# Loads of the residual input moved from SyncE's to GpSimd's DMA queue, and one reciprocal of four columns split into four, in a two-layer transformer kernel

## The chip, the cores and the metric

The kernel runs on the 8 cores of one Trainium2 chip. Each core works on one sequence of the batch of eight (4096 tokens of 1024 features), with no exchange between cores. The time is that of the slowest core, in microseconds (us); smaller is better. A core has five engines with in-order instruction queues: TensorE (PE, whose weight loads are told apart as PEld), VectorE (DVE), ScalarE (ACT), GpSimd (POOL) and SyncE (SP). SyncE and GpSimd issue the DMA transfers here, and 16 DMA engines carry them out.

## The reference

Two layers, each attention and feed-forward with the residual added and a layer norm behind it. Of the set-up of inputs and of the arithmetic of attention only the calls are kept:

```python
x = _layernorm(x + _L0_attn_ref(x, L0_attn_Wq, L0_attn_Wk, L0_attn_Wv, L0_attn_Wo, L0_attn_bo))
x = _layernorm(x + _L0_ffn_ref(x, L0_ffn_rail_maker, L0_ffn_rail_up_proj, L0_ffn_w_cproj))
x = _layernorm(x + _L1_attn_ref(x, L1_attn_W_qkv, L1_attn_b_qkv))
x = _layernorm(x + _L1_ffn_ref(x, L1_ffn_kernel, L1_ffn_bias, L1_ffn_a, L1_ffn_b))
# attention, 16 heads of 64: softmax(q k^T / 8) v; layer 0 then multiplies by Wo and adds bo
# L0 ffn: gelu(rail_up(rail_maker(x))) @ w_cproj.T, 16384 hidden features
# L1 ffn: x @ int4_quantised(kernel) + bias + (x @ a) @ b
```

## The kernel before, in words

**The scheduler.** The program is a list of steps that `Sched.step` records in the order of the code. Each step belongs to one engine, and each engine runs its own steps in that order. `Sched.emit` puts a semaphore wait ahead of a step wherever a step on another engine, or a transfer, wrote what it reads or still uses what it writes. Transfers are steps too: `S.dma(queue, out, in)` puts one on the queue of SyncE (`"sync"`) or of GpSimd (`"gpsimd"`); all of them have line 145. A queue has at most eight transfers in flight: a transfer also waits for the one eight places before it in its queue. A waiting transfer holds everything behind it in its queue.

**The four stages.** They run one after the other with a barrier between them. Internal copies of the activations pass through DRAM: X in float32 and XBF in bfloat16.

- Layer 0's attention (`build_l0attn`, names l0a): projections into DRAM, then attention by head pairs and query groups of 512, then a tail, "phase D", that goes over the 4096 rows in 8 spans of 512. `onorm` (line 632) divides a head's sums by the softmax denominators: one reciprocal of four columns, 128x4, then four multiplications. It reads one of the PSUM banks M0 to M3, of which two consecutive query groups use different pairs, and its result goes out through one staging tile.
- The tail of layer 0's attention, per span: four loads of X tiles (`l0a_xsp`, 128x1024 each, 512 KB, two sets of buffers) and eight transposed loads of the attention output (`l0a_otf`, two sets), both on SyncE; bias additions on VectorE (line 665); four groups of 16 matmuls with Wo on TensorE, in two PSUM banks by turns (line 677); their accumulation on VectorE (line 685); then `emit_ln`.
- `emit_ln` (line 178) sums each tile on VectorE (line 186) and its squares on ScalarE, works out the statistics of the whole span, normalises tile by tile on VectorE (line 216), and stores each tile twice on POOL, as float32 and as bfloat16: eight stores for a span of four tiles.
- Behind this tail the block matrix of layer 0's feed-forward is built (names gm), not touched by the change.
- Layer 0's feed-forward (`build_l0ffn`, l0f): 8 spans of 512 rows, each in four groups of 32 hidden blocks. SyncE loads X tiles (`l0f_xsp`, two sets), eight transposed activations (`l0f_xT`), and for each group 32 transposed weight tiles (`l0f_wt`, one set, 1024 in all). TensorE and ScalarE make the 32 hidden blocks (lines 1155 and 1160), then TensorE multiplies them with the weights in four row groups (line 1174), each accumulated into an X tile by VectorE (line 1183); after the fourth group `emit_ln`.
- Layer 1's attention (`build_l1attn`, l1a): as layer 0's, without Wo. Its tail loads for each of the four tiles of a span an X tile (`l1a_xsp`, two sets) and a tile of the attention output (`l1a_ocl`, one set) in turn on SyncE, adds them (line 966) and calls `emit_ln`.
- Layer 1's feed-forward (`build_l1ffn`, l1f): the 4 MB kernel is loaded and quantised, then 4 spans of 1024 rows with one set of eight X tiles (`l1f_xsp`) and one set of eight transposed activations (`l1f_xT`). On VectorE the bias additions (line 338) come first, then the casts of the low-rank products (line 357), for which TensorE's main matmuls (line 369) wait; then accumulation (line 382) and `emit_ln` with 16 stores.

The order of the code sets what stands behind what: in each span the X loads are recorded first, and the eight or sixteen stores last.

Of the kernel before, what the change touches and what calls it, by code (L numbers as in the profile page):

```python
# [15 lines left out]
P = 128  # L16
# [210 lines left out]
def build_l1ffn(S, nc, E, aps, ps, pre="l1f", dbg=None):  # L227
# [14 lines left out]
    xsp = [E(nc.sbuf_tensor(f"{pre}_xsp{i}", [P, D], F32)) for i in range(TPS)]  # L242
# [84 lines left out]
    for sp in range(NSP):  # L327
        r0 = sp * SPAN
        xk = [(f"{pre}xsp", i) for i in range(TPS)]
        xtk = [(f"{pre}xT", c) for c in range(NF)]  # L330
        for i in range(TPS):
            S.dma("sync", xsp[i][:], aps["X"][r0 + i * P: r0 + (i + 1) * P, :],
                  writes=[xk[i]], reads=[], tag=f"ldx_{sp}_{i}")
# [115 lines left out]
def build_l0attn(S, nc, E, aps, ps, pre="l0a", dbg=None):  # L449
# [56 lines left out]
    for qg in range(NQG):  # L506
        r0 = qg * QG
# [59 lines left out]
    for p in range(NPAIR):  # L567
# [14 lines left out]
        for qg in range(NQG):  # L582
# [44 lines left out]
            for hl in range(2):  # L627
# [4 lines left out]
                def onorm(e, om=om):  # L632
                    lview = om[:, 0:260].rearrange("p (c g) -> p c g", g=65)[:, :, 64:65]
                    S.bz(e, e.reciprocal(rq[:, 0:4], lview))
                    for c in range(4):
                        ins = e.tensor_scalar(ocst[:, c * 64:(c + 1) * 64],
                                              om[:, c * 65: c * 65 + 64],
                                              rq[:, c:c + 1], None, ALU.mult)
                    return ins
# [12 lines left out]
    for sp in range(NQG):  # L652
        r0 = sp * QG
# [4 lines left out]
        for i in range(4):  # L658
            S.dma("sync", xspb[i][:], aps["X"][r0 + i * P: r0 + (i + 1) * P, :],
                  writes=[xk[i]], tag=f"D_ldx_{sp}_{i}")  # L660
# [59 lines left out]
def build_l1attn(S, nc, E, aps, ps, pre="l1a", dbg=None):  # L720
# [150 lines left out]
    for p in range(NPAIR):  # L871
# [14 lines left out]
        for qg in range(NQG):  # L886
# [44 lines left out]
            for hl in range(2):  # L931
# [4 lines left out]
                def onorm(e, om=om):  # L936
                    lview = om[:, 0:260].rearrange("p (c g) -> p c g", g=65)[:, :, 64:65]
                    S.bz(e, e.reciprocal(rq[:, 0:4], lview))
                    for c in range(4):
                        ins = e.tensor_scalar(ocst[:, c * 64:(c + 1) * 64],  # L940
                                              om[:, c * 65: c * 65 + 64],
                                              rq[:, c:c + 1], None, ALU.mult)
                    return ins
# [12 lines left out]
    for sp in range(NQG):  # L956
# [4 lines left out]
        for i in range(4):  # L961
            S.dma("sync", xspb[i][:], aps["X"][r0 + i * P: r0 + (i + 1) * P, :],
                  writes=[xk[i]], tag=f"D_ldx_{sp}_{i}")
# [122 lines left out]
def build_l0ffn(S, nc, E, aps, ps, pre="l0f", dbg=None):  # L1086
# [44 lines left out]
    for sp in range(NSP):  # L1131
# [5 lines left out]
        for i in range(4):  # L1137
            S.dma("sync", xspb[i][:], aps["X"][r0 + i * P: r0 + (i + 1) * P, :],
                  writes=[xk[i]], tag=f"F_ldx_{sp}_{i}")
# [294 lines left out]
```

How the kernel before makes its waits and increments, by code:

```python
            def body(e, mine=mine, eng_name=eng_name):  # L103
                waited = {}
                self._cur_eng = eng_name
                for st in mine:
                    for d in sorted(st["deps"]):
                        kind = st["deps"][d]
                        ds = steps[d]
                        if ds["mark"] is None:
                            continue
                        if not self._dep_needs_sync(ds, st, kind):
                            continue
                        key, v = ds["mark"]
                        if waited.get(key, 0) >= v:
                            continue
                        e.wait_ge(sems[key], v)
                        waited[key] = v
                    if st["dma"]:
                        tk, tv = st["throttle"]
                        if tv > 0 and waited.get(tk, 0) < tv:
                            e.wait_ge(sems[tk], tv)
                            waited[tk] = tv
                    instr = st["fn"](e)
                    if st["mark"] is not None:
                        key = st["mark"][0]
                        instr.then_inc(sems[key], 16 if st["dma"] else 1)
# [3 lines left out]
    def bz(self, e, instr):  # L131
        en = self._cur_eng
        self._bcnt[en] += 1
        instr.then_inc(self._bsem[en], 1)
        e.wait_ge(self._bsem[en], self._bcnt[en])
        return instr
```

## Time and profile before

| | us |
|---|---|
| median of 2 runs (10548.51 to 10587.61) | 10568.06 |
| the profiled execution | 10502.35 |
| its span, slowest of 8 cores (10324.6 to 10500.8) | 10500.8 |
| busy in the span: PE / ACT / DVE / POOL | 7320.4 / 4946.7 / 1408.3 / 914.7 |

The span is the time from the first to the last instruction on the slowest core, core 4, and all rows below are of that core, in us from the start of the span. In it, layer 0's attention with its tail lasts until about 3500, the building of the block matrix until 3826, layer 0's feed-forward until 6780, layer 1's attention with its tail until 10016 and layer 1's feed-forward to the end. Register, branch and DMA-issuing work does not count as busy, except that POOL's issues of transfers show as its instructions. A row of SPq is the issue of a transfer, or of several that follow each other, in SyncE's queue.

### The profile page before, as it was taken

To read this page: it belongs to the slowest core of one execution; us is meant where nothing else is said; L and a number is where in the kernel's file an instruction comes from. 1 tells how busy PE (TensorE), PEld (TensorE's weight loads), DVE (VectorE), ACT (ScalarE), POOL (GpSimd) and SP (SyncE) were. 2 spreads that over 40 slices of the span, in tenths; PEclk is the share of its full clock that TensorE was granted. 3 is DMA by queue.
4 is the path that set the end of the run, shared out by engine and by line. 5 is a ranking of instruction groups with operands and counts; after the bars stand their busy time and mean duration, and the time that the engine had idled before them with its cause. 6 is when DMAs were issued, how large, how long until landed. Compare 5 with 4: busy or idle time off the path is not lost.

```text
span 10500.8 us, 165290 instructions; the slowest of 8 cores (10324.6 to 10500.8 us)
## 1 busy us (share of the span) xinstructions
PE 7320.4 (70%) x57504; PEld 3503.2 (33%) x57832; DVE 1408.3 (13%) x3295; ACT 4946.7 (47%) x5833; POOL 914.7 (9%) x1596
## 2 busy tenths in 40 slices
PE   0087777778886338888888888766777888888333
PEld 0044444444442113333333333233344444444111
DVE  0032000000003310000000000043200000000343
ACT  0002999888884002222222222111488888888511
POOL 0043000000000320000000000033100000000101
PEclk9998888777767557788888888798777766776566
DMA  9922000000004336566566656511100000000544
GB/s 108 119 72 72 18 18 17 18 5 17 25 5 114 93 64 106 101 109 109 104 118 116 109 109 120 112 56 51 47 21 20 22 20 8 21 23 8 185 130 120
DMA packets 1557066, 711.54 MB, mean 68 GB/s; under 512 B 1467682, under 2 KB 1468349, under 8 KB 1550303
## 3 DMA queue, kind: packets, MB, share of 16 engines
q1 hardware_dynamic: 1463744, 463.24, 22.3%
q0 software_dynamic: 92512, 237.70, 11.1%
q8 instruction: 483, 7.91, 0.3%
q14 instruction: 327, 2.68, 0.1%
HBM read 259.79 MB, written 229.11 MB: 47 GB/s over the span
## 4 chain that ended last, share of the span: by engine, by line
PE 41%; ACT 20%; SPq 14%; issue 8%; DMA 8%; another core or an unknown queue 4%; DVE 3%; POOL 0%; ACTq 0%; DVEq 0%; POOLq 0%
SPq L145 14%; ACT l0a_pt L621 10%; ACT l1a_pt L925 10%; PE ps_spb L1174 6%; PE ps_spa L1174 6%; PE ps_m L899 5%; PE ps_m L595 5%; PE ps_spb L614 3%; PE ps_spa L918 3%; PE ps_spb L918 2%; DMA l0a_vd<-l0a_vst 2%; PE ps_spb L815 2%; PE ps_spa L614 2%; DMA gm_rup<-RUP 1%
## 5 line engine op out<-in xcount | busy, mean ns | idle before, releaser
L1160 ACT ACTIVATE l0f_hc<-ps_m 128x512 bf16<-128x512 f32 x1024 | 573.4, 596 | 1720.8 <-PE ps_m L1155 1638.4
L899 PE MATMUL ps_m<-l1a_v,l1a_pt 128*128 128x65 bf16 x16384 | 1032.4, 217 | 442.8 <-ACT l1a_pt L925 420.0
L595 PE MATMUL ps_m<-l0a_v,l0a_pt 128*128 128x65 bf16 x16384 | 975.8, 210 | 498.9 <-ACT l0a_pt L621 481.1
L899 PEld LDWEIGHTS ps_m<-l1a_v,l1a_pt 128*128 128x128 bf16 x16384 | 798.5, 112 | 1197.5 <-issue 1197.5
L1174 PE MATMUL ps_spa<-l0f_wt,l0f_hc 128*128 128x512 bf16 x4014 | 1029.2, 419 | 199.3 <-DMA l0f_wt<-g_wcpb 188.9
L925 ACT ACTIVATE l1a_pt<-ps_spa 128x1024 bf16<-128x1024 f32 x1024 | 1048.2, 1024 | 235.1 <-PE ps_spa L920 202.1
L595 PEld LDWEIGHTS ps_m<-l0a_v,l0a_pt 128*128 128x128 bf16 x16384 | 753.6, 108 | 1196.5 <-issue 1196.5
L621 ACT ACTIVATE l0a_pt<-ps_spa 128x1024 bf16<-128x1024 f32 x1024 | 1048.0, 1023 | 182.2 <-PE ps_spa L616 143.4
L925 ACT ACTIVATE l1a_pt<-ps_spb 128x1024 bf16<-128x1024 f32 x1024 | 1046.2, 1022 | 70.7 <-PE ps_spb L920 37.5
L621 ACT ACTIVATE l0a_pt<-ps_spb 128x1024 bf16<-128x1024 f32 x1024 | 1045.9, 1021 | 71.3 <-PE ps_spb L616 49.8
L1174 PE MATMUL ps_spb<-l0f_wt,l0f_hc 128*128 128x512 bf16 x4014 | 924.1, 389 | 4.9
L1155 PE MATMUL ps_m<-l0f_xT,l0f_mz 128*128 128x512 bf16 x1003 | 513.1, 538 | 294.6 <-ACT l0f_hc L1160 239.4
L1174 PEld LDWEIGHTS ps_spa<-l0f_wt,l0f_hc 128*128 128x128 bf16 x4096 | 427.4, 106 | 796.3 <-issue 462.1
L1174 PEld LDWEIGHTS ps_spb<-l0f_wt,l0f_hc 128*128 128x128 bf16 x4096 | 409.0, 100 | 509.8 <-issue 114.4
L920 PE MATMUL ps_spa<-l1a_qt,l1a_kt 64*128 64x512 bf16 x1024 | 515.4, 503 | 0.0
L918 PE MATMUL ps_spa<-l1a_qt,l1a_kt 64*128 64x512 bf16 x1024 | 513.5, 501 | 0.0
L920 PE MATMUL ps_spb<-l1a_qt,l1a_kt 64*128 64x512 bf16 x1024 | 510.5, 499 | 0.0
L918 PE MATMUL ps_spb<-l1a_qt,l1a_kt 64*128 64x512 bf16 x1024 | 509.0, 497 | 0.0
L525 PE MATMUL ps_spa<-l0a_xT,l0a_wq 128*128 128x512 bf16 x484 | 133.3, 415 | 503.8 <-DMA l0a_xT<-XBF 499.4
L616 PE MATMUL ps_spa<-l0a_qt,l0a_kt 64*128 64x512 bf16 x1024 | 482.4, 471 | 0.0
L614 PE MATMUL ps_spa<-l0a_qt,l0a_kt 64*128 64x512 bf16 x1024 | 481.2, 470 | 0.0
L616 PE MATMUL ps_spb<-l0a_qt,l0a_kt 64*128 64x512 bf16 x1024 | 478.8, 468 | 0.0
(195 smaller groups left out, 5776.5 us busy)
## 6 DMA issues: line engine op xcount, KB each, us to landing
g_wcpb<-WCP POOLq DMA_DIRECT2D x8, 4096.0 KB, 175.0
l0a_xsp<-X SPq DMA_DIRECT2D x32, 512.0 KB, 8.2
X<-l0a_xsp POOLq DMA_DIRECT2D x32, 512.0 KB, 6.4
l0f_xsp<-X SPq DMA_DIRECT2D x32, 512.0 KB, 5.7
l0f_wt<-g_wcpb SPq DMA_TRANSPOSE x1024, 4.3
X<-l0f_xsp POOLq DMA_DIRECT2D x32, 512.0 KB, 12.2
l1a_ocd<-l1a_ocst POOLq DMA_DIRECT2D x128, 128.0 KB, 2.4
l1a_xsp<-X SPq DMA_DIRECT2D x32, 512.0 KB, 8.2
```

Source lines behind the costliest of these rows:

```text
L145: return self.step(q, lambda e: e.dma_start(out=out, in_=in_, **kw), reads=list(reads) + extra, writes=writes, dma=True, tag=tag)
L595: last = e.matmul(OH[hl][:, c * 65:(c + 1) * 65], ptb[:, hl * 512 + c * P: hl * 512 + (c + 1) * P], vb[:, j * 160 + hl * 80: j * 160 + hl ...
L614: e.matmul(SP[:, 0:512], kb[0:64, j * P:(j + 1) * P], qb[0:64, q0:q0 + QG], start=True, stop=True)
L616: return e.matmul(SP[:, 512:1024], kb[64:128, j * P:(j + 1) * P], qb[64:128, q0:q0 + QG], start=True, stop=True)
L621: S.step("scalar", lambda e, SP=SP, ptb=ptb: e.activation(ptb[:], SP[:], AF.Exp, scale=0.125), reads=spk, writes=[ptk], tag=f"C_exp_{p}_{q ...
L899: last = e.matmul(OH[hl][:, c * 65:(c + 1) * 65], ptb[:, hl * 512 + c * P: hl * 512 + (c + 1) * P], vb[:, j * 160 + hl * 80: j * 160 + hl ...
L918: e.matmul(SP[:, 0:512], kb[0:64, j * P:(j + 1) * P], qb[0:64, q0:q0 + QG], start=True, stop=True)
L920: return e.matmul(SP[:, 512:1024], kb[64:128, j * P:(j + 1) * P], qb[64:128, q0:q0 + QG], start=True, stop=True)
L925: S.step("scalar", lambda e, SP=SP, ptb=ptb: e.activation(ptb[:], SP[:], AF.Exp, scale=0.125), reads=spk, writes=[ptk], tag=f"C_exp_{p}_{q ...
L1155: S.step("tensor", lambda e, c=c, fc=fc, zp=zp, xTsb=xTsb: e.matmul(zp[:], mz[:, c * P:(c + 1) * P], xTsb[fc][:], start=True, stop=True), ...
L1160: S.step("scalar", lambda e, i=i, zp=zp: e.activation(hc[i][:], zp[:], AF.Gelu), reads=[zk], writes=[(f"{pre}hc", i)], tag=f"F_g_{sp}_{sup ...
L1174: last = e.matmul(ps[:, eh * 512:eh * 512 + 512], hc[i][:, tc * P:(tc + 1) * P], wts[i][:, eh * 512:eh * 512 + 512], start=(i == 0), stop= ...
```

## The change

Two edits, each at several places. The loads of X tiles, 32 in each stage and 128 in all, go to GpSimd's queue instead of SyncE's. The reciprocal in `onorm`, in both attention stages, is taken column by column, each followed by the multiplication that uses it; `S.bz` adds a semaphore wait between the two.

```diff
@@ build_l1ffn
         for i in range(TPS):
-            S.dma("sync", xsp[i][:], aps["X"][r0 + i * P: r0 + (i + 1) * P, :],
+            S.dma("gpsimd", xsp[i][:], aps["X"][r0 + i * P: r0 + (i + 1) * P, :],
                   writes=[xk[i]], reads=[], tag=f"ldx_{sp}_{i}")
@@ build_l0attn and build_l1attn, onorm
-                    lview = om[:, 0:260].rearrange("p (c g) -> p c g", g=65)[:, :, 64:65]
-                    S.bz(e, e.reciprocal(rq[:, 0:4], lview))
                     for c in range(4):
+                        S.bz(e, e.reciprocal(rq[:, c:c + 1],
+                                             om[:, c * 65 + 64: c * 65 + 65]))
                         ins = e.tensor_scalar(ocst[:, c * 64:(c + 1) * 64],
@@ tails of build_l0attn and build_l1attn, and build_l0ffn (tag F_ldx)
-            S.dma("sync", xspb[i][:], aps["X"][r0 + i * P: r0 + (i + 1) * P, :],
+            S.dma("gpsimd", xspb[i][:], aps["X"][r0 + i * P: r0 + (i + 1) * P, :],
                   writes=[xk[i]], tag=f"D_ldx_{sp}_{i}")
```

POOL's queue in the tail of layer 0's attention, between span 0 and span 1; X1 and X1B are the float32 and bfloat16 outputs, the first number of an X tile is its set of buffers and the second its place in the span, and + marks what the change adds:

```order
 L145 DMA X1<-l0a_xsp0_3 128x1024
 L145 DMA X1B<-l0a_xsp0_3 128x1024
+L145 DMA l0a_xsp1_0<-X 128x1024
+L145 DMA l0a_xsp1_1<-X 128x1024
+L145 DMA l0a_xsp1_2<-X 128x1024
+L145 DMA l0a_xsp1_3<-X 128x1024
 L145 DMA X1<-l0a_xsp1_0 128x1024
 L145 DMA X1B<-l0a_xsp1_0 128x1024
```

The loads of span 1 stand behind the last stores of span 0 and ahead of the first of span 1; the other spans, layer 1's tail and layer 0's feed-forward have the same pattern.

SyncE's queue in layer 1's feed-forward, all four spans, with - for what stood there before:

```order
-L145 DMA l1f_xsp<-X 128x1024 x8
-L145 DMA_TRANSPOSE l1f_xT<-X3B 128x1024 x8
-L145 DMA l1f_xsp<-X 128x1024 x8
-L145 DMA_TRANSPOSE l1f_xT<-X3B 128x1024 x8
-L145 DMA l1f_xsp<-X 128x1024 x8
-L145 DMA_TRANSPOSE l1f_xT<-X3B 128x1024 x8
-L145 DMA l1f_xsp<-X 128x1024 x8
-L145 DMA_TRANSPOSE l1f_xT<-X3B 128x1024 x8
+L145 DMA_TRANSPOSE l1f_xT<-X3B 128x1024 x32
```

The eight X loads of each span no longer stand ahead of the transposed loads. On TensorE and ScalarE no instruction moves.

## Rows read from the trace of the kernel before

**Rows 1.** Stretches: the second attention tail (stretch, length, busy us by engine, clock, DMA share, GB/s)
```profile
9830.00:10010.00 180.00, 0.00 (x0) 0.00 (x0) 106.09 (x144) 49.52 (x144) 38.49 (x64) 0.50 1.00 314
```

**Rows 2.** One tile's instructions: normalisations of X (min/median/max ns, first and last start us)
```profile
L216 DVE TENSOR_SCALAR l0a_xsp<-l0a_xsp,l0a_lnstat x32: 803/808/815, 3290.9 to 3494.3; 128x1024 f32<-128x1024 f32 x32
...
L216 DVE TENSOR_SCALAR l1a_xsp<-l1a_xsp,l1a_lnstat x32: 805/808/816, 9850.8 to 10004.3; 128x1024 f32<-128x1024 f32 x32
```

**Rows 3.** Order of time, first attention tail: start, us, engine, line, operation, names, [idle before]
```profile
3290.86 2.98 DVE L216 TENSOR_SCALAR l0a_xsp<-l0a_xsp,l0a_lnstat 128x1024 f32<-128x1024 f32 x4 [0.70 <-ACT l0a_lnstat L210]
...
3292.29 0.94 POOL L145 DMA_DIRECT2D X<-l0a_xsp  x1 [38.43 <-DVE l0a_xsp L216]
...
3293.76 4.62 DVE L665 TENSOR_TENSOR l0a_xsp<-l0a_xsp,l0a_bobc 128x1024 f32<-128x1024 f32 x4
...
3309.03 1.22 DVE L685 TENSOR_TENSOR l0a_xsp<-l0a_xsp,ps_spb 128x1024 f32<-128x1024 f32 x1 [2.23 <-PE ps_spb L677]
...
3317.23 2.98 DVE L216 TENSOR_SCALAR l0a_xsp<-l0a_xsp,l0a_lnstat 128x1024 f32<-128x1024 f32 x4 [0.70 <-ACT l0a_lnstat L210]
...
3329.35 6.32 PE L677 MATMUL ps_spa<-l0a_wo,l0a_otf 128*128 128x512 bf16 x16 [20.43 <-DMA l0a_otf<-l0a_ocd]
```

**Rows 4.** The chain that ended last, at the end of the second attention tail: start, us
```profile
10007.86 8.57 DMA X3B<-l1a_xsp
```

**Rows 5.** DMA issues, layer 1's feed-forward: names, queue, KB each, median us to landing
```profile
l1f_ksb<-KER SPq DMA_DIRECT2D x1, 4096.0 KB, 13.6
...
l1f_abf<-Aw POOLq DMA_DIRECT2D x1, 32.0 KB, 15.8
```

**Rows 6.** One tile's landings: X tiles of layer 0's feed-forward
```profile
DMA to landing us min/median/max: 3.4/10.5/18.6
```

**Rows 7.** Order of time on DVE, layer 0's feed-forward: first and last span boundary, pauses
```profile
4250.25 1.22 DVE L1183 TENSOR_TENSOR l0f_xsp<-l0f_xsp,ps_spb 128x1024 f32<-128x1024 f32 x1 [15.58 <-PE ps_spb L1174]
...
4305.92 1.22 DVE L1183 TENSOR_TENSOR l0f_xsp<-l0f_xsp,ps_spa 128x1024 f32<-128x1024 f32 x1 [43.21 <-PE ps_spa L1174]
...
4347.36 1.22 DVE L1183 TENSOR_TENSOR l0f_xsp<-l0f_xsp,ps_spb 128x1024 f32<-128x1024 f32 x1 [12.59 <-PE ps_spb L1174]
...
4395.15 1.22 DVE L1183 TENSOR_TENSOR l0f_xsp<-l0f_xsp,ps_spa 128x1024 f32<-128x1024 f32 x1 [46.56 <-PE ps_spa L1174]
...
6398.65 1.22 DVE L1183 TENSOR_TENSOR l0f_xsp<-l0f_xsp,ps_spb 128x1024 f32<-128x1024 f32 x1 [12.59 <-PE ps_spb L1174]
...
6456.41 1.22 DVE L1183 TENSOR_TENSOR l0f_xsp<-l0f_xsp,ps_spa 128x1024 f32<-128x1024 f32 x1 [45.00 <-PE ps_spa L1174]
...
6497.85 1.22 DVE L1183 TENSOR_TENSOR l0f_xsp<-l0f_xsp,ps_spb 128x1024 f32<-128x1024 f32 x1 [12.59 <-PE ps_spb L1174]
...
6537.96 1.22 DVE L1183 TENSOR_TENSOR l0f_xsp<-l0f_xsp,ps_spa 128x1024 f32<-128x1024 f32 x1 [38.88 <-PE ps_spa L1174]
```

**Rows 8.** Order of time in SyncE's queue, around the first span boundary of that stage
```profile
4189.26 2.07 SPq L145 DMA_DIRECT2D l0f_xsp<-X  x4
...
4268.13 9.81 SPq L145 DMA_TRANSPOSE l0f_wt<-g_wcpb  x1
```

**Rows 9.** Stretches: 20 us at that boundary, after the stores' issue
```profile
4261.00:4281.00 20.00, 14.73 (x28) 2.91 (x28) 1.71 (x3) 15.30 (x29) 4.80 (x8) 0.50 1.11 217
```

**Rows 10.** Order of time, layer 1's feed-forward, spans 0 and 1
```profile
10094.61 0.67 DVE L357 CAST l1f_t<-ps_m 16x512 bf16<-16x512 f32 x1
...
10100.31 3.19 PE L369 MATMUL ps_spa<-l1f_kq,l1f_xT 128*128 128x512 bf16 x7 [1.31 <-DVE l1f_t L357]
...
10148.92 5.87 DVE L216 TENSOR_SCALAR l1f_xsp<-l1f_xsp,l1f_lnstat 128x1024 f32<-128x1024 f32 x8 [0.71 <-ACT l1f_lnstat L210]
...
10206.20 3.19 PE L369 MATMUL ps_spa<-l1f_kq,l1f_xT 128*128 128x512 bf16 x7 [1.31 <-DVE l1f_t L357]
```

**Rows 11.** Order of time on DVE: the last query group of layer 0's attention
```profile
3246.88 0.18 DVE L634 RECIPROCAL l0a_rq<-ps_m 128x4 f32<-128x4 f32 x1 [31.38 <-PE ps_m L595]
...
3247.52 0.86 DVE L636 TENSOR_SCALAR l0a_ocst<-ps_m,l0a_rq 128x64 bf16<-128x64 f32 x4 [0.46 <-DVE l0a_rq L634]
```

More of the change, by code:

```diff
@@ L936, in onorm @@
                 def onorm(e, om=om):
-                    lview = om[:, 0:260].rearrange("p (c g) -> p c g", g=65)[:, :, 64:65]
-                    S.bz(e, e.reciprocal(rq[:, 0:4], lview))
                     for c in range(4):
+                        S.bz(e, e.reciprocal(rq[:, c:c + 1],
+                                             om[:, c * 65 + 64: c * 65 + 65]))
                         ins = e.tensor_scalar(ocst[:, c * 64:(c + 1) * 64],
@@ L961, in build_l1attn @@
         for i in range(4):
-            S.dma("sync", xspb[i][:], aps["X"][r0 + i * P: r0 + (i + 1) * P, :],
+            S.dma("gpsimd", xspb[i][:], aps["X"][r0 + i * P: r0 + (i + 1) * P, :],
                   writes=[xk[i]], tag=f"D_ldx_{sp}_{i}")
@@ L1137, in build_l0ffn @@
         for i in range(4):
-            S.dma("sync", xspb[i][:], aps["X"][r0 + i * P: r0 + (i + 1) * P, :],
+            S.dma("gpsimd", xspb[i][:], aps["X"][r0 + i * P: r0 + (i + 1) * P, :],
                   writes=[xk[i]], tag=f"F_ldx_{sp}_{i}")
```

## The prediction

> **What bounds the kernel now.** I read the stages first, each by the unit that has no idle time there. Nine tenths of the span are projections, attention and feed-forward work that the change hardly enters. It enters the tails: the stages that add the residual input X, normalise and store. The second attention tail keeps the 16 DMA engines busy all the time, at 314 GB/s [rows 1]. The length of these two tails is the distance from one span's normalisation to the next: the first of eight spans starts normalising at 3290.9 and the last tile of the eighth at 3494.3, which is 2.2 us after its span's first (3 of 4 steps in 2.98 us, [rows 3]), so seven periods take 201.2 us, 28.7 each; in the second tail 151.3 us, 21.6 each [rows 2].
>
> Then the order of time in the first tail [rows 3]. VectorE's normalisation starts at 3290.86 (call it N), the bias adds to the next X tiles follow at 3293.76 with no wait (four in 4.62 us, 1.16 each), because X is there already; the last accumulation starts at 3309.03 and the next normalisation 8.2 us after it, at 3317.23: a period of 26.4. The following period is longer: in SyncE's queue the X loads, which wait for the stores of the buffer that they fill, stand ahead of the transposed loads; these land late, and TensorE idles 20.43 us for them.
>
> In layer 0's feed-forward I read the starts of the accumulations: from a span's last to the next span's first 55.7 us pass at the first boundary and 57.8 at the last of the seven (mean 56.7); between two groups inside a span 47.8 (4347.36 to 4395.15) and, near the end, 40.1 (mean of all 24 such pauses 44.7) [rows 7]. The difference of 12.0 us falls where the stores are: one weight transpose holds SyncE for 9.81 us [rows 8], and the DMA engines are full [rows 9]. The X loads for the next span went out at 4189, in the matmul phase [rows 8], and cost nothing.
>
> **What the loads wait for now.** The POOL queue is in order, and the loads of span s+1 stand behind the eight stores of span s. So they are issued once normalisation s is over, whatever the buffers. Their second limit, eight transfers in flight per queue, lets the first load go when the first of these stores has landed, which is earlier. The first store is issued 1.43 us after N [rows 3]. With nothing beside them, eight stores have all landed 14.3 us after N: the last span's N is 10004.3-2.2, and its last store lands at 10007.86+8.57 [rows 2, 4]. A lone transfer takes 3.4 us [rows 6], so the stores follow each other at (14.3-1.4-3.4)/7 = 1.36 us. A load of 512 KB after a first: the 4 MB load takes 13.6 [rows 5], so (13.6-3.4)/7 = 1.46 us, 5.8 for a span's four. I take it that they run after the stores in the same queue: the fourth load lands at N+20.1.
>
> **First attention tail: +80 us.** The fourth bias add started at N+2.9+3*1.16 = N+6.4 and now starts at N+20.1, 13.7 later; all behind it (two accumulations, two matmul groups that wait for their banks, statistics) is unchanged, so the period is 26.4+13.7 = 40.1. In it the transposed loads are never late, since nothing stands ahead of them on SyncE: that relief is counted, as I set 40.1 against the mean of 28.7: 7 x 11.4 = 80. Bounds: +50 if loads and stores share the engines and land at N+16; +110 if half speed.
>
> **Second attention tail: +47 us.** Here the last addition of a span starts when the fourth load lands, N+20.1, and the next normalisation, as in the first tail, 8.2 later: 28.3 against 21.6, 7 x 6.7 = 47. The other operand's loads remain on SyncE, are issued after the previous additions and land while VectorE normalises. Bounds: 0, if the bytes alone set this stage, and +75.
>
> **Layer 0's feed-forward: +46-2 us.** The loads leave the matmul phase and fall behind the stores, where weight transposes end the wait. Eight stores (8 x 1.36 = 10.9 us of transfer) lengthen the boundary by 12.0; 5.8 us of loads in the same proportion by 6.4; seven boundaries, 46 (bounds 0 and 84, the latter the price of the stores once more). X itself is late for nobody: VectorE stands idle 43.21 us ahead of the first accumulation [rows 7]. At the stage's start SyncE issues four loads less, 2.07 us [rows 8] (0 to 5 with what they hold up).
>
> **Layer 1's feed-forward: -40+7 us.** Here SyncE's eight X loads wait one by one for the stores of the single buffer, and only then come the transposed loads. Span 1's matmuls start 57.3 us after the normalisation (10148.92 to 10206.20) [rows 10]. Afterwards the transposed loads go when the last matmul of the span is done. X then decides: 16 stores and 8 loads through one queue, 14.3+8 x 1.36+8 x 1.46 = 36.9 us, the last bias add 1.2, and 5.7 from the cast behind it to the first matmul (10094.61 to 10100.31): 43.8. That saves 13.5, three times 40 (bounds 20 and 55). Against it, at the start, six of the eight loads go beside the 4 MB kernel load for which VectorE waits. A 32 KB transfer of the POOL queue took 15.8 us beside it [rows 5], so the two queues share; six loads are 8.8 us, of which I take 7 (0 to 9). The Trainium skill's page "DMA: Bandwidth & Descriptors" (Queues, rings and completion order) says that each DMA engine goes round the queues that have work, a packet at a time. By it the kernel load is delayed by nearly all that the other queue carries meanwhile; if instead the first queue came first, the term would be 0.
>
> **Reciprocals: +4 us.** In place of one there are four per head. A reciprocal takes 0.18 us, and from its start to the first multiplication 0.64 pass [rows 11]: three more are 0.5 to 1.9 us. 256 times that is 140 to 490 us of VectorE, but it stood idle 31.38 us for TensorE before this one [rows 11], and the banks that it frees are wanted one query group later. Only the last query group's two heads in each layer are on the path, four times 1. Without that cover it would be all.
>
> **Sum.** 80+47+44-33+4 = 142 us. The profiled execution had a span of 10500.8 in 10502.4 us; it would come to 10644. It ran 66 us below the median of the runs shown, 10568; I put the difference on the median: 10710.
>
> **Rivals.**
> A: loads through the POOL queue run at half speed. Then four take 11.7, and each term grows: 41 in each attention tail, 46 in the first feed-forward, 3 x 11.7 = 35 in the second: +163, in all 10873, slower by 2.9%. Two per cent (211 us) is passed from 2.1 us a load. For it: no load of X ever used this queue, and a 32 KB transfer of it took 15.8 us beside other work [rows 5]. Against: its stores alone follow at 1.36 us.
> B: the two places in which the DMA engines are full [rows 1, 9] are set by bytes, which the change doesn't add: the second tail and the first feed-forward lose nothing. 142-47-46 = 49: 10617. For it: the 100% share. Against: the adds and the 8.2 us behind them leave the engines little to do once the loads come last.
> C: SyncE is relieved, and X is late for nobody, because the loads get through before the adds that want them: the first tail goes at 26.4 a span (7 x -2.3 = -16), layer 1's feed-forward gains its 40, layer 0's start its 2, and the reciprocals cost 4: 10514. For it: the 20.43 us of TensorE [rows 3]. Against: the loads' place on POOL behind the stores. The Trainium skill's "Perfetto Trace Analysis" (DMA Optimizations) advises to spread DMAs over the issuing engines where issue is the bottleneck, and would stand on this side.
>
> **Chances.** My forecast 0.60, A 0.15, B 0.20, C 0.05. All but A lie within 2% (about what a measurement of this kernel can tell from no change); of my own cases a few pass it when the bounds fall together, and part of A stays below. So faster 0.01, same 0.82, slower 0.17. The range reaches from short of B to near A: 10585 to 10830.
>
> **What would show it.** Right: VectorE's normalisation starts 38 to 42 us apart in the first tail and 26 to 30 in the second, and DVE waits for X there; boundaries near 63 us in layer 0's feed-forward, pauses inside spans unchanged; in layer 1's the wait of TensorE for the transposed loads gone and some 92 us a span. Wrong: X landing before the next bias add, or transposes no longer than now at the boundaries.

## The result, and the profile after

The changed kernel took 10779.5 us (median of 11 runs, 10691.2 to 10900.0), the kernel before beside it 10573.6 (10 runs, 10456.9 to 10726.4). In some executions of either kernel the cores of one half of the chip run at a lower granted clock, and the ratio is taken over the others alone: 1.018, with a 95% interval of 1.012 to 1.024, some 189 us. That is slower, clear of no change, but short of the two per cent that counts as a difference here. 10710 was forecast with 10585 to 10830. The profiled execution took 10650.5 us, its slowest core, core 1, spans 10648.9; all rows of the kernel after are of that core where nothing else is said.

Single profiles differ by more than any of the terms, because the granted clock of the long stages differs from core to core and run to run (0.776 to 0.806 over the cores of this one execution). So the stages are compared, each by the starts of its own instructions, as a mean over the eight cores:

| stage (what is measured) | before | after | difference | forecast |
|---|---|---|---|---|
| first attention tail, 7 periods | 205.7 | 291.9 | +86 | +80 |
| second attention tail, 7 periods | 147.7 | 213.8 | +66 | +47 |
| layer 0's feed-forward, 7 boundaries | 375.4 | 427.0 | +52 | +46 |
| layer 0's feed-forward, the 24 pauses inside spans | 1058.6 | 1040.2 | -18 | 0 |
| layer 1's feed-forward, 3 periods | 314.1 | 280.0 | -34 | -40 |
| from the second tail's last normalisation to that stage's first | 147.1 | 146.9 | 0 | +7 |
| last span's first normalisation to the end | 34.4 | 28.2 | -6 | 0 |

Their sum is 146 us. From the start to the first normalisation 27 us are added, and layer 1's attention takes off 7 (from layer 0's last accumulation to the second tail's first normalisation); with these the mean span of the eight cores grew by 166, from 10418.2 to 10583.9. Of the change these two parts hold little but the reciprocals, and their times vary by 54 to 98 us from core to core in either kernel. The pauses inside spans vary more after the change (975 to 1116 us) than before (1046 to 1074), so that layer 0's feed-forward as a whole grew by 33 us and not by 52; why is open. The 206 us between the medians and the 189 of the ratio come from other executions with other clocks.

The tails first, by the rows of single tiles that answer to [rows 2] (min/median/max ns, first and last start):

```profile
L216 DVE TENSOR_SCALAR l0a_xsp<-l0a_xsp,l0a_lnstat x32: 805/808/814, 3309.4 to 3602.3; 128x1024 f32<-128x1024 f32 x32
...
its engine sat idle before it (us, times) until:
...
  DMA l0a_xsp<-X: 113.7, 10
...
L216 DVE TENSOR_SCALAR l1a_xsp<-l1a_xsp,l1a_lnstat x32: 806/807/812, 9978.5 to 10192.8; 128x1024 f32<-128x1024 f32 x32
```

Read as before, (3602.3-2.2-3309.4)/7 = 41.5 us a span in the first tail, against 28.7, and (10192.8-2.2-9978.5)/7 = 30.3 in the second, against 21.6. A wait that did not exist before stands in the list of what ended the idle time: X, 113.7 us. The order of time in the first tail shows it span by span; these rows answer to [rows 3]:

```profile
3309.40 2.98 DVE L216 TENSOR_SCALAR l0a_xsp<-l0a_xsp,l0a_lnstat 128x1024 f32<-128x1024 f32 x4 [0.70 <-ACT l0a_lnstat L210]
3310.82 0.95 POOL L145 DMA_DIRECT2D X<-l0a_xsp  x1 [39.26 <-DVE l0a_xsp L216]
...
3315.63 0.53 POOL L145 DMA_DIRECT2D l0a_xsp<-X  x1
...
3327.33 5.00 DVE L665 TENSOR_TENSOR l0a_xsp<-l0a_xsp,l0a_bobc 128x1024 f32<-128x1024 f32 x4 [14.95 <-DMA l0a_xsp<-X]
...
3333.61 5.25 PE L677 MATMUL ps_spa<-l0a_wo,l0a_otf 128*128 128x512 bf16 x16 [25.61 <-DVE l0a_xsp L685]
...
3350.61 2.98 DVE L216 TENSOR_SCALAR l0a_xsp<-l0a_xsp,l0a_lnstat 128x1024 f32<-128x1024 f32 x4 [0.70 <-ACT l0a_lnstat L210]
```

POOL issues the four loads from 6.2 us after the start of the normalisation on, all behind the eight stores; the first bias add waits for X until 3327.33, that is N+17.9, where it used to start at N+2.9. TensorE now waits for VectorE (25.61 us) and no longer for the transposed loads.

The boundary in layer 0's feed-forward, in order of time on VectorE and TensorE, answers to [rows 7]:

```profile
4314.70 1.22 DVE L1183 TENSOR_TENSOR l0f_xsp<-l0f_xsp,ps_spb 128x1024 f32<-128x1024 f32 x1 [12.59 <-PE ps_spb L1174]
4379.85 1.22 DVE L1183 TENSOR_TENSOR l0f_xsp<-l0f_xsp,ps_spa 128x1024 f32<-128x1024 f32 x1 [52.70 <-PE ps_spa L1174]
...
4347.58 8.60 PE L1174 MATMUL ps_spa<-l0f_wt,l0f_hc 128*128 128x512 bf16 x32 [0.39 <-issue]
4363.65 5.64 PE L1174 MATMUL ps_spa<-l0f_wt,l0f_hc 128*128 128x512 bf16 x16 [7.47 <-DMA l0f_wt<-g_wcpb]
4374.45 5.30 PE L1174 MATMUL ps_spa<-l0f_wt,l0f_hc 128*128 128x512 bf16 x16 [5.16 <-DMA l0f_wt<-g_wcpb]
```

65.2 us where [rows 7] had 55.7, and TensorE waits twice for weights, 12.6 us in all; at the first boundary of the kernel before it waited once, 3.07 us:

```profile
4300.51 5.30 PE L1174 MATMUL ps_spa<-l0f_wt,l0f_hc 128*128 128x512 bf16 x16 [3.07 <-DMA l0f_wt<-g_wcpb]
```

VectorE's accumulation waits for TensorE, not for X. As a mean over the cores, TensorE's waits for weights at the seven boundaries grew from 27.9 to 64.4 us, while those inside the spans were 120.8 and then 109.7. Over the whole stage the matmuls stood idle for weights for 188.9 us before and 273.8 us after on the cores whose rows are shown here, which have the most of it in each kernel (mean of the cores 162.0 and 187.0). The longest time that one transposed load held SyncE went from 10.3 to 14.9 us there (9.7 to 11.3 over the cores before, 10.7 to 15.4 after):

```profile
L145 SPq DMA_TRANSPOSE l0f_wt<-g_wcpb x1024: 1143/1222/14853, 3958.9 to 6857.6; - x171
its engine sat idle before it (us, times) until:
...
  DMA l0f_wt<-g_wcpb: 273.8, 59
```

Layer 1's feed-forward, second span, answers to [rows 10]:

```profile
10337.82 6.84 SPq L145 DMA_TRANSPOSE l1f_xT<-X3B  x4
10345.19 5.87 DVE L216 TENSOR_SCALAR l1f_xsp<-l1f_xsp,l1f_lnstat 128x1024 f32<-128x1024 f32 x8 [0.71 <-ACT l1f_lnstat L210]
...
10373.68 10.16 DVE L338 TENSOR_TENSOR l1f_xsp<-l1f_xsp,l1f_biasbc 128x1024 f32<-128x1024 f32 x8 [22.62 <-DMA l1f_xsp<-X]
...
10389.07 3.47 PE L369 MATMUL ps_spa<-l1f_kq,l1f_xT 128*128 128x512 bf16 x8 [0.93 <-DVE l1f_t L357]
```

The transposed loads are issued before the normalisation begins, VectorE waits for X, and the matmuls start 43.9 us after the normalisation (before 57.3).

### The profile page after: what moved, and what is told of

It reads as the page before. It is cut to its first block, busy times and chain, and to the rows that moved or that the text cites. A ratio compares the mean times of both kernels' runs of the same rounds, so it can differ in the third digit from the quotient of the medians.

```text
span 10648.9 us, 167076 instructions; the slowest of 8 cores (10475.9 to 10648.9 us)
## 1 busy us (share of the span) xinstructions
PE 7268.4 (68%) x57832; PEld 3474.6 (33%) x57832; DVE 1536.7 (14%) x4063; ACT 4942.5 (46%) x5833; POOL 982.4 (9%) x1724
## 4 chain that ended last, share of the span: by engine, by line
PE 39%; ACT 20%; SPq 14%; issue 9%; DMA 8%; another core or an unknown queue 4%; DVE 4%; POOL 1%; ACTq 0%; DVEq 0%; POOLq 0%
SPq L145 14%; ACT l0a_pt L621 9%; ACT l1a_pt L925 9%; PE ps_spb L1174 6%; PE ps_spa L1174 6%; PE ps_m L899 5%; PE ps_m L595 5%; PE ps_spb L918 2%; PE ps_spb L614 2%; PE ps_spa L918 2%; PE ps_spa L614 2%; DMA l0a_vd<-l0a_vst 2%; DMA gm_rup<-RUP 1%; DMA l0f_wt<-g_wcpb 1%
## 5 line engine op out<-in xcount | busy, mean ns | idle before, releaser
L899 PE MATMUL ps_m<-l1a_v,l1a_pt 128*128 128x65 bf16 x16384 | 1008.2, 214 | 470.0 <-ACT l1a_pt L925 446.0
L1174 PE MATMUL ps_spa<-l0f_wt,l0f_hc 128*128 128x512 bf16 x4096 | 1031.7, 417 | 281.1 <-DMA l0f_wt<-g_wcpb 273.8
L1174 PE MATMUL ps_spb<-l0f_wt,l0f_hc 128*128 128x512 bf16 x4096 | 894.5, 379 | 0.0
L920 PE MATMUL ps_spa<-l1a_qt,l1a_kt 64*128 64x512 bf16 x1024 | 501.6, 490 | 0.0
L918 PE MATMUL ps_spa<-l1a_qt,l1a_kt 64*128 64x512 bf16 x1024 | 500.3, 489 | 0.0
L920 PE MATMUL ps_spb<-l1a_qt,l1a_kt 64*128 64x512 bf16 x1024 | 498.2, 486 | 0.0
L918 PE MATMUL ps_spb<-l1a_qt,l1a_kt 64*128 64x512 bf16 x1024 | 496.9, 485 | 0.0
L616 PE MATMUL ps_spb<-l0a_qt,l0a_kt 64*128 64x512 bf16 x1024 | 484.9, 474 | 0.0
L614 PE MATMUL ps_spb<-l0a_qt,l0a_kt 64*128 64x512 bf16 x1024 | 483.8, 472 | 0.0
```

Of the source, the lines that this page charges most:

```text
L614: e.matmul(SP[:, 0:512], kb[0:64, j * P:(j + 1) * P], qb[0:64, q0:q0 + QG], start=True, stop=True)
L616: return e.matmul(SP[:, 512:1024], kb[64:128, j * P:(j + 1) * P], qb[64:128, q0:q0 + QG], start=True, stop=True)
L899: last = e.matmul(OH[hl][:, c * 65:(c + 1) * 65], ptb[:, hl * 512 + c * P: hl * 512 + (c + 1) * P], vb[:, j * 160 + hl * 80: j * 160 + hl ...
L918: e.matmul(SP[:, 0:512], kb[0:64, j * P:(j + 1) * P], qb[0:64, q0:q0 + QG], start=True, stop=True)
L920: return e.matmul(SP[:, 512:1024], kb[64:128, j * P:(j + 1) * P], qb[64:128, q0:q0 + QG], start=True, stop=True)
L1174: last = e.matmul(ps[:, eh * 512:eh * 512 + 512], hc[i][:, tc * P:(tc + 1) * P], wts[i][:, eh * 512:eh * 512 + 512], start=(i == 0), stop= ...
```

## The experiments

To try the causes apart I used kernels in which every transposed load is a plain load of as many bytes; the transposition itself is left out. They are compared mainly with one another. Apart from the kernels before and after no kernel with transposed loads was measured, so what transposed loads do is read from those two.

### The change on plain loads

The base (plain_before) is the kernel before with edits like this one; plain_after is the kernel after with the same.

```diff
-                S.dma("sync", wts[i][:], WCPB[:, c * P:(c + 1) * P],
-                      reads=wcpbk, writes=[wtk[i]], ..., transpose=True)
+                S.dma("sync", wts[i][:],
+                      WCPB[(c % 8) * P:(c % 8 + 1) * P, (c // 8) * D:(c // 8 + 1) * D],
+                      reads=wcpbk, writes=[wtk[i]], ...)
```

Expected of plain_before:

> The kernel before with every transposed load replaced by a plain load of as many bytes into the same tile (so the matmuls of all four blocks work on untransposed weights and activations; all else, the X loads and their order too, stays). It is the base for the other plain kernels. Expected: the second attention tail, which has no transposed load, as in the kernel before, 21.6 us a span (20.3 to 21.6 over the cores); the first tail 26.4 us a span in every period, because what made every other period longer were transposed loads that land late; layer 0's feed-forward shorter, since a group's 32 weight loads are 8 MB, some 27 us at 314 GB/s, where a pause between groups took 40 to 48 us. If the late transposed loads were not the cause in the first tail, it stays at 28.7.

Expected of plain_after:

> The kernel after with the same plain loads. My theory (X queues behind the stores on POOL): the first tail 41.5 us a span as in the kernel after, because there X and not the transposed loads came last, so the change costs 7 x 15 = 105 us in it here; the second tail 30.3; layer 1's feed-forward gains little here (0 to 5 us a span, against 11.4 with transposed loads), since what the change gained there was the transposed loads' place behind X on SyncE, and plain ones are quick; the boundaries of layer 0's feed-forward are some 5.8 us longer each than in the plain kernel before if bytes in full DMA engines set them (seven: 40), and 0 to 2 longer each if the price was that transposes are held while another queue works. Rival for the reciprocals: attention 140 to 490 us longer than in the plain kernel before; mine: no longer (within 40 us).

Measured, seven periods or boundaries and three periods, mean of the cores (of plain_late cores 4 to 7 alone and of plain_swap cores 0 to 3, chosen as for the ratio):

| kernel | first tail | second tail | boundaries | layer 1's feed-forward |
|---|---|---|---|---|
| plain_before | 179.6 | 150.5 | 342.2 | 301.1 |
| plain_after | 290.6 | 212.8 | 345.1 | 276.9 |
| plain_ahead | 185.6 | 151.1 | 343.0 | 276.4 |
| plain_late | 260.8 | 177.9 | 341.2 | 280.0 |
| plain_mixed | 289.1 | 228.2 | 342.2 | 281.0 |
| plain_l1f | 178.6 | 150.2 | 343.3 | 278.4 |
| plain_swap | 178.5 | 150.2 | 342.0 | 276.9 |

The rows behind the first two lines, normalisations of X in each tail, core 1 (line 221 here is line 216 of the kernel before), first of plain_before:

```profile
L221 DVE TENSOR_SCALAR l0a_xsp<-l0a_xsp,l0a_lnstat x32: 806/808/812, 3218.7 to 3400.6; 128x1024 f32<-128x1024 f32 x32
...
L221 DVE TENSOR_SCALAR l1a_xsp<-l1a_xsp,l1a_lnstat x32: 804/807/814, 9386.6 to 9539.7; 128x1024 f32<-128x1024 f32 x32
```

and of plain_after:

```profile
L221 DVE TENSOR_SCALAR l0a_xsp<-l0a_xsp,l0a_lnstat x32: 804/807/816, 3329.3 to 3624.8; 128x1024 f32<-128x1024 f32 x32
...
L221 DVE TENSOR_SCALAR l1a_xsp<-l1a_xsp,l1a_lnstat x32: 804/806/812, 9663.4 to 9881.0; 128x1024 f32<-128x1024 f32 x32
```

(3400.6-2.2-3218.7)/7 = 25.7 us a span against 41.9, and 21.6 against 30.8. So the transposed loads were what lengthened the first tail before: with plain ones it falls from 28.7 to 25.7, though TensorE still waits 57.3 us for them (92.1 before), and 26.4 had been expected. The change costs 111 us there when they are plain, about as expected (105). The second tail, which has none, loses about what it lost in the real kernel (62 and 66 us in seven periods). From the start to the first tail's first normalisation it is 41 us more, from layer 0's feed-forward to the second tail's 12; in plain_ahead, with one reciprocal, 29 and 7, and in a second run of the base itself (base_again) 34 and 2. So the reciprocals cost attention no 140 us. The medians of the runs, 10168.0 and 10477.7, differ by 310 us, the stages of the table and the end by 146; the rest is in the long stages, with a granted clock of 0.780 to 0.821 in the one profile and 0.768 to 0.793 in the other.

Two expectations failed. Layer 1's feed-forward still gained 24 us in three periods, where I had said 0 to 15: see plain_l1f. And the boundaries neither grew by 40 us nor tell anything of the transposes, because in these kernels the weights are not what they wait for. The same rows as above, in plain_after, core 1:

```profile
4298.91 1.22 DVE L1189 TENSOR_TENSOR l0f_xsp<-l0f_xsp,ps_spb 128x1024 f32<-128x1024 f32 x1 [12.59 <-PE ps_spb L1180]
...
4306.48 1.28 ACT L214 ACT_TABLE_LOAD   x1 [4.67 <-DVE l0f_lnstat L207]
...
4309.66 1.08 ACT L1166 ACTIVATE l0f_hc<-ps_m 128x512 bf16<-128x512 f32 x2
...
4331.79 14.95 PE L1180 MATMUL ps_spa<-l0f_wt,l0f_hc 128*128 128x512 bf16 x64 [0.39 <-issue]
```

After the last accumulation ScalarE does the statistics and loads a table, its first gelu starts 10.8 us later, the 32 gelus take 22, and then 64 matmuls run without a stop. Such a boundary is 48 us; in plain_before it is 342.2/7 = 48.9, 11.6 more than a pause inside a span (895.5/24 = 37.3), with no wait of TensorE for weights in it.

### Queue, place in the queue, or lateness

plain_ahead leaves the X loads on POOL and records those of the next span ahead of the stores (both tails, layer 0's feed-forward); one reciprocal per head.

```diff
+        if sp == 0:
+            ldx(0)
...
+        if sp + 1 < NQG:
+            ldx(sp + 1)          # S.dma("gpsimd", xsp[(sp + 1) % 2][i][:], ...)
         emit_ln(S, nc, E, f"{pre}{b_}", xspb, xk, 4,
```

> The plain kernel after with one reciprocal per head, and with the X loads of span s+1 still on the POOL queue but recorded ahead of the stores of span s, in both attention tails and in layer 0's feed-forward. My theory (the place in the queue is what costs): the first tail 26.4 us a span, the second 21 to 22, and no addition on VectorE waits for X; at the boundaries of layer 0's feed-forward the loads run right behind the stores of the span before, one span early, so X is late for nobody, but the bytes lie where they lay: boundaries as in the plain kernel after. Rival 1 (loads through POOL's queue are slow wherever they stand): 35 us or more a span in the first tail and 28 or more in the second. Rival 2 (a late X is what a boundary costs): boundaries as in the plain kernel before.

plain_late does the opposite in the tails: no X load is on POOL, but each waits for the last normalisation.

```diff
+            S.dma("sync", xspb[i][:], aps["X"][r0 + i * P: r0 + (i + 1) * P, :],
+                  reads=[(f"{pre}xsp", 1 - b_, 3)] if sp else [],
+                  writes=[xk[i]], tag=f"D_ldx_{sp}_{i}")
```

> Plain loads, one reciprocal per head. In layer 0's feed-forward the X loads of span s+1 stay on the POOL queue but wait for a gelu result of the second group of span s, so that they go in its matmul phase. In both attention tails they are back on SyncE, behind the span's other loads, and wait for the last normalisation of the span before. Layer 1's feed-forward as after. My theory (lateness costs, not the kind of queue): the boundaries as in the plain kernel before; the tails stay long although no X load uses POOL: the loads go at N+3.8 and share the DMA engines with the stores, so X lands at N+14 to N+20: 34 to 40 us a span in the first tail and 24 to 28 in the second. Rival (the kind of queue costs): the boundaries as in the plain kernel after, and the tails at 26.4 and 21.6.

Both tails of plain_ahead, core 1:

```profile
L221 DVE TENSOR_SCALAR l0a_xsp<-l0a_xsp,l0a_lnstat x32: 804/807/815, 3322.6 to 3511.2; 128x1024 f32<-128x1024 f32 x32
...
  DMA l0a_xsp<-X: 6.8, 2
...
L221 DVE TENSOR_SCALAR l1a_xsp<-l1a_xsp,l1a_lnstat x32: 806/807/812, 9566.6 to 9718.7; 128x1024 f32<-128x1024 f32 x32
...
  DMA l1a_xsp<-X: 56.2, 26
```

26.6 and 21.4 us a span: with the same loads on the same queue the price is gone but for 6 of 111 us in the first tail (185.6 against 179.6; the second run of the base has 182.5). In the first tail the fourth load lands 4 to 5 us ahead of the normalisation. In the second it lands 12 to 15 us behind it from the second span on, since the loads wait in the queue for the transfers eight places before them, and VectorE waits for X at times (56.2 us), but no longer than for its other operand in the base (59.1): that tail is full of transfers. And of plain_late, core 4:

```profile
L221 DVE TENSOR_SCALAR l0a_xsp<-l0a_xsp,l0a_lnstat x32: 806/808/815, 3198.0 to 3462.4; 128x1024 f32<-128x1024 f32 x32
...
L221 DVE TENSOR_SCALAR l1a_xsp<-l1a_xsp,l1a_lnstat x32: 806/808/814, 9478.4 to 9658.7; 128x1024 f32<-128x1024 f32 x32
```

37.5 and 25.4 us a span, with no X load on POOL. In the first tail the fourth load lands 16 to 18 us after the normalisation here and 21.5 to 22.6 in plain_after. So there lateness alone costs 12 of the 16 us and standing behind the stores in one queue the other 4; in the second 4 of 9, and the queue 5. The times came as expected in both kernels; that no addition would wait for X in plain_ahead did not. The kind of queue costs at most the 6 us above. That loads and stores share the engines when they are on two queues is seen in 20 us of this second tail (DMA view: queue, packets, MB, share of 16 engines):

```profile
q0 software_dynamic: 972, 2.80, 50.0%
q1 hardware_dynamic: 931, 3.42, 43.5%
```

The boundaries stayed at 341 to 343 in both, which decides nothing, as said.

### Why the loads land later than worked out

In the kernel after the fourth load lands at N+21.4 to N+22.5 on core 1, and not at N+20.1 (N is the start of the normalisation before it). plain_mixed puts each X load of the next span right behind the two stores of the same tile.

> The plain kernel with the X loads ahead, changed in the two attention tails: each X load of span s+1 is recorded on POOL right behind the two stores of the same tile of span s, so stores and loads alternate (two, one, two, one) where the change puts eight stores ahead of four loads. In the kernel after the stores land every 1.4 us from N+4.9 to N+15, the first load 2.5 us after the last store and the others 1.26 apart, the fourth at N+21.5. Theory 1 (twelve transfers go through the queue one after the other, and the extra microsecond is paid once): the fourth load lands at N+20 to N+22 all the same, and the tails stay at 41 and 30 us a span. Theory 2 (each turn from stores to loads costs an extra microsecond): four turns, the fourth load at N+24 to N+26, tails 44 and 33.

The tile rows of core 1:

```profile
L221 DVE TENSOR_SCALAR l0a_xsp<-l0a_xsp,l0a_lnstat x32: 805/808/812, 3330.4 to 3623.8; 128x1024 f32<-128x1024 f32 x32
...
L221 DVE TENSOR_SCALAR l1a_xsp<-l1a_xsp,l1a_lnstat x32: 805/808/812, 9574.3 to 9808.9; 128x1024 f32<-128x1024 f32 x32
```

41.6 us a span in the first tail, as in plain_after: there twelve transfers take as long in either order, and turning from stores to loads four times costs nothing more (theory 1). In the second tail 33.2 against 30.8, as theory 2 had it, but I do not take it for that: there X now comes early enough for the first additions, these release loads of the other operand among the rest, and the twelve share the engines with them. The last period of this tail bears that out, since behind it no load of the other operand is left: it takes 28.5 to 30.6 us over the cores where the six before take 31.7 to 34.2, with the fourth load at N+20.1 to N+22.2 where it lands at N+23.3 to N+25.6 before.

### Layer 1's feed-forward

plain_l1f is plain_before with only this stage's X loads on POOL; plain_swap leaves them on SyncE, behind the other eight loads.

```diff
 plain_l1f
-            S.dma("sync", xsp[i][:], aps["X"][r0 + i * P: r0 + (i + 1) * P, :],
+            S.dma("gpsimd", xsp[i][:], aps["X"][r0 + i * P: r0 + (i + 1) * P, :],
 plain_swap
-        for i in range(TPS):    # ldx, then ldxT
+        for c in range(NF):     # ldxT, then ldx
```

> The plain kernel before with only layer 1's feed-forward changed: its X loads on the POOL queue, as in the change. The stage gained 24 us in three periods in the plain kernel after (301.1 to 276.9, mean of the cores), not the 0 to 15 that I had expected. My theory now: the place of the eight other loads behind the X loads on SyncE, which wait one by one for the stores, costs some 8 us a span even where those are plain, and their slow issue as transposes the rest (11.4 in all). So here the stage takes 277 us for three periods, all other stages as in the plain kernel before (first tail 25.6 a span, second 21.5, boundaries 342), and the program's end, where POOL drained for 8.6 us with no X load on its queue and for 2.3 with 128, somewhere between; in all 24 to 31 us less than the plain kernel before, 0.3%, less than a comparison of times tells. Rival: the gain needs the other stages' loads on POOL too (SyncE less loaded before the stage): 290 or more.

> The plain kernel before with all X loads left on SyncE; in layer 1's feed-forward the eight other loads of a span are recorded ahead of the eight X loads. Theory (the order on SyncE is what gained, not POOL): the stage takes 277 us for three periods (272 to 282), as with the X loads on POOL. Rival (another queue is needed, because X on SyncE still waits store by store): it stays at 295 or more. The end: POOL drains as in the kernel before, 8.6 us.

Three periods took 278.4 and 276.9 us against 301.1: both as expected. What gained was the order, and POOL was not needed for it. In plain_before, core 1, SyncE's queue shows what stood in the way:

```profile
9687.15 5.87 DVE L221 TENSOR_SCALAR l1f_xsp<-l1f_xsp,l1f_lnstat 128x1024 f32<-128x1024 f32 x8 [0.71 <-ACT l1f_lnstat L215]
...
9693.55 28.14 SPq L145 DMA_DIRECT2D l1f_xsp<-X  x8
...
9722.28 3.97 SPq L145 DMA_DIRECT2D l1f_xT<-X3B  x8
...
9740.85 3.57 PE L374 MATMUL ps_spa<-l1f_kq,l1f_xT 128*128 128x512 bf16 x8 [0.93 <-DVE l1f_t L362]
```

The issue of the eight X loads, which wait for stores, lasts until N+34.5, and only then go the others. Plain, these are issued in 3.97 us; transposed, in the kernel before, in 10.99:

```profile
10183.52 10.99 SPq L145 DMA_TRANSPOSE l1f_xT<-X3B  x8
```

From the normalisation to the matmuls it is 52.7 us in plain_before and 57.0 in the kernel before, but 44.6 in plain_after and in the kernel after alike (means of the cores). So the place behind X costs 8 us a span with plain loads and another 4 with transposed ones, and ahead of X the transposed loads cost nothing that shows.

Of all variants plain_l1f should be the one to beat its base, by 28 us: 22.7 in the stage and 5.6 at the end. Both were timed once more on one chip.

> The plain kernel before again, as the base on the same chip for the kernel beside it: 0.970 to 0.986 of the kernel before.

> Again the plain kernel with only layer 1's feed-forward changed (its X loads on POOL): of all variants the one that should beat both ends of the change. By its stages (22.7 us in three periods, 5.6 us at the end) it should be 28 us shorter than the plain kernel before, 0.3%: its ratio to the kernel before 0.003 lower than that of the plain kernel before beside it. If the attention's clock differs from run to run as it did so far (its stages varied by 40 us and more between cores and runs), the two intervals overlap and the gain rests on the stages alone.

0.9704 (0.9637 to 0.9771) and 0.9700 (0.9637 to 0.9763) of the kernel before: no difference in time can be shown. By stages the gain is there again, 305.2 to 283.5 and 34.4 to 28.8 us.

### Reciprocals alone

plain_recip is plain_before with the change's reciprocals.

> The plain kernel before with only the reciprocals changed: four of 128x1 for each head in place of one of 128x4. My forecast: hidden but for the last query group of each layer, +4 us, which no comparison of times shows: ratio to the kernel before as that of the plain kernel before, 0.978 (0.970 to 0.986), and from a head's first reciprocal to its last multiplication 0.5 to 1.9 us more on VectorE. Rival, no cover: 140 to 490 us more, ratio 0.992 to 1.025.

Its four runs gave 10173.7 to 10598.3 us, too far apart for a ratio; its slowest core spans 10172.1 us, that of the base 10172.3. An uncovered 140 to 490 us is not there. The price on VectorE is in the trace of the kernel after, last query group of layer 0:

```profile
3260.85 0.17 DVE L634 RECIPROCAL l0a_rq<-ps_m 128x1 f32<-128x1 f32 x1 [32.24 <-PE ps_m L595]
...
3262.52 0.28 DVE L636 TENSOR_SCALAR l0a_ocst<-ps_m,l0a_rq 128x64 bf16<-128x64 f32 x1
```

A head takes 3262.80-3260.85 = 1.95 us; before it took 1.50 (3246.88 to 3247.52+0.86, [rows 11]). That is 0.45 more, a little under the 0.5 to 1.9 expected, and 115 us over 256 heads, behind 32 us of idle time. From the last reciprocal to the first normalisation plain_recip takes 0.1 us less than plain_before in layer 0 and 1.2 less in layer 1, so nothing of it shows at the end of attention either.

## Why the prediction was right, point by point

The time lay in the range and nearest to the likeliest case. The forecast sum of 142 us stands against 166 in the mean span of the two profiled executions and 189 by the ratio. Three terms had the right cause: both tails and layer 1's feed-forward. The size in layer 0's feed-forward came out by luck.

**First tail, +80: +86.** Right, step by step: X issued behind the stores, bias adds late, transposed loads out of the way. The period is 41.5 and not 40.1, since the fourth load lands 1.4 us later than worked out. The mean of 28.7 as the thing to compare with was right too, since after the change TensorE has no wait for transposed loads in the seven periods. The upper bound of +110 for half speed should have been +121, as rival A has it (80 + 41).

**Second tail, +47: +66.** The cause was right (plain_ahead gives all of it back), the size was not. The step that failed is "the fourth load lands at N+20.1", with two parts. The stores land at N+15 and not at N+14.3, which had been read where no loads run; and the first load does not follow the last store by 1.46 us but by 2.3 to 3.3 (2.5 in the first span of the first tail), the others by about 1.26. In this order of time of the kernel after, the last addition starts at N+23.0 (10001.48, N is 9978.47) and the next normalisation 8.2 us later, as predicted:

```profile
9996.84 1.23 DVE L966 TENSOR_TENSOR l1a_xsp<-l1a_xsp,l1a_ocl 128x1024 f32<-128x1024 f32 x1 [15.40 <-DMA l1a_xsp<-X]
...
10001.48 1.23 DVE L966 TENSOR_TENSOR l1a_xsp<-l1a_xsp,l1a_ocl 128x1024 f32<-128x1024 f32 x1 [0.39 <-issue]
...
10009.68 2.98 DVE L216 TENSOR_SCALAR l1a_xsp<-l1a_xsp,l1a_lnstat 128x1024 f32<-128x1024 f32 x4 [0.70 <-ACT l1a_lnstat L210]
```

Two more microseconds a span are 15 of the 19 us that were missing; the rest is that the core of [rows 2] had the longest second tail of the eight.

**Layer 0's feed-forward, +46: +52.** The size came out, its derivation did not. "Eight stores lengthen the boundary by 12.0; loads in the same proportion" took that difference for the price of the stores. The plain kernels have it too, 11.6 us, with no wait for weights: it is the statistics and ScalarE's table load ahead of the gelus. The kernel before says so itself: from the last accumulation to the first gelu 10.9 us pass at a boundary and 0.2 inside a span, and from the first of the matmuls with the weights to the accumulation 20.5 at a boundary and 22.5 inside (means of the cores), so the stores cost nothing there. Besides, seven times 6.4 are 45 and not 46, and core 4 has the longest boundaries of the eight: by the mean of the cores (53.6 against 44.1 us) the same proportion would have given 35. What the change adds does stand where predicted, in the matmuls' time at a boundary, 20.5 to 27.9 us, most of it in waits for weights (27.9 to 64.4 us over seven). The 2 us at the start were not saved: from the first tail's last normalisation to the stage's first accumulation it is 413.6 us before and 414.0 after. Whether transposed loads are held because the engines are full or because another queue works beside them stays open; that X is late for nobody is plain from the rows.

**Layer 1's feed-forward, -40: -34.** Right in its cause, with 43.9 us from the normalisation to the matmuls where 43.8 was worked out. Over all cores and spans it is 57.0 to 44.6, 12.4 a span where 13.5 was forecast, and the rest of a span took 1.1 longer, which is open. Against it, "+7 at the start" failed; that -33 was forecast for stage and start together and -34 measured is two misses that cancel. The kernel load takes 13.6 to 21.3 us on the cores before and 13.8 to 21.1 after; on core 2 of the kernel after it landed after 13.9 us with all six X loads in the other queue. The DMA view of just that stretch (10068.7 to 10082.6) says why (queue, packets, MB, share of 16 engines; q0 is POOL's queue, q1 SyncE's), and below it that of the 5 us from 10075 to 10080, in which both had work:

```profile
q1 hardware_dynamic: 1336, 4.30, 89.5%
q0 software_dynamic: 1012, 0.05, 11.6%
...
q1 hardware_dynamic: 451, 1.85, 99.3%
q0 software_dynamic: 449, 0.01, 13.5%
```

The two queues carried 451 and 449 packets, one for one, and POOL's were the small ones of the two 32 KB loads that stand ahead of X there, 0.05 MB in all. That agrees with the round of packets in the Trainium skill's page "DMA: Bandwidth & Descriptors" (Queues, rings and completion order), by count; whether the profile's packets are that page's, which are bundles of descriptors, the trace does not tell. I had counted the X loads behind them and the bytes in place of the packets. Why the load takes 14 us on some cores and 21 on others, in both kernels, was not tried.

**Reciprocals, +4.** Hidden, as said; of the 4 nothing clear shows. From the last reciprocal to the first normalisation it is +1.6 us in layer 0 and -1.4 in layer 1, and 0.45 a head where 1 was taken.

**The rivals.** A, half speed on POOL, is refuted by plain_ahead and by the 1.26 us from one landing to the next. B, bytes set both places, is refuted for the second tail, which grew by 9 us a span with the same bytes, and for the boundaries of layer 0's feed-forward, which grew on every core (359 to 397 us before, 408 to 457 after). C's relief is there, TensorE no longer waits for transposed loads in the first tail; but X comes later than they did. The Trainium skill's page "Perfetto Trace Analysis" (DMA Optimizations) also says that it may make sense to give loads and stores an issuing engine each. The first tail agrees: 25.7 us a span apart (plain_before), 41.9 together (plain_after), though together and early it is 26.6 (plain_ahead).

## What to carry to other kernels

A prefetch is early only by its place: moved to a queue where it stands behind the stores of the work before, it is issued when that work is over, however many buffers it has. Look where it is recorded before asking which queue is faster, and where a load waits for stores, put what waits for nothing ahead of it. When two queues are to share, count their packets, and what stands at the head of each.

## What the runs showed that I had not expected

The end of the program got shorter by 6.3 us on every core, with the last span's stores at the same distance from their normalisation. From the last normalisation to the end it was 10500.8-10471.4 = 29.4 us before and 10648.9-10625.8 = 23.1 after (heading and row of the tile, here of after):

```profile
core 1 of [0, 1, 2, 3, 4, 5, 6, 7], span 10648.9 us
...
L216 DVE TENSOR_SCALAR l1f_xsp<-l1f_xsp,l1f_lnstat x32: 806/809/812, 10345.2 to 10625.8; 128x1024 f32<-128x1024 f32 x32
```

In the trace the last long record of GpSimd, a drain, makes the difference: 8.56 us before and 2.27 after, the same on all eight cores. It changes with the transfers on its queue, but not in proportion: 8.56 us with no X load there (plain_before and plain_swap too), 2.92 with 32 (plain_l1f), 7.17 with 64 (plain_late) and 2.27 with 128. Counted from the last span's first normalisation the end took 34.4, 28.8, 33.1 and 28.2 us. Why is open.

Behind the last store in one queue the first load landed 2.3 to 3.3 us later, where loads follow each other at about 1.26; that is 1 to 2 us once, and in the first tail it came to nothing more with four turns from stores to loads.
